# Loops of their own for the last periods of a fused attention and feed-forward kernel

**Profiler page.** The page is one execution under the profiler, slowest core; times in us unless marked ns, Lnnn a source line. Parts: engine busy times, 40 slices in busy tenths (PEclk is TensorE's granted clock), DMA queues, the critical chain, the costliest instruction groups (busy, mean ns, idle before and its releaser), DMA issues.

```text
span 1145.4 us, 22101 instructions; the slowest of 8 cores (1130.4 to 1145.4 us)
## 1 busy us (share of the span) xinstructions
PE 1020.7 (89%) x6806; PEld 487.2 (43%) x6806; DVE 712.2 (62%) x1367; ACT 407.4 (36%) x925; POOL 317.6 (28%) x550
## 2 busy tenths in 40 slices
PE   0599999999999999999795849899988999999993
PEld 0244444444444444444342323344445444444441
DVE  2454788999999999987686766622642512112653
ACT  1233454454454444445343411255145311111000
POOL 6021233333333333338353434002000032201110
PEclk9999999999999999999897978799989999999997
DMA  9993456555546455358858314201710099801311
GB/s 181 211 157 86 115 123 166 117 136 155 138 122 157 111 141 129 94 126 177 157 107 193 93 39 97 52 1 30 119 20 1 13 152 152 126 1 40 145 56 55
DMA packets 131311, 122.77 MB, mean 107 GB/s; under 512 B 98688, under 2 KB 98944, under 8 KB 131200
## 3 DMA queue, kind: packets, MB, share of 16 engines
q1 hardware_dynamic: 108768, 74.67, 26.4%
q0 software_dynamic: 22432, 46.69, 22.9%
HBM read 111.29 MB, written 21.05 MB: 116 GB/s over the span
## 4 chain that ended last, share of the span: by engine, by line
PE 79%; DVE 6%; DMA 4%; issue 4%; POOL 2%; ACT 2%; DVEq 1%; SPq 1%; ACTq 0%; POOLq 0%
PE pd L788 17%; PE ff L1042 13%; PE pd L779 9%; PE pd L755 8%; PE ff L1060 7%; PE fd L921 4%; PE fd L1024 2%; DMA oT<-oo 2%; PE fd L931 2%; DMA idpc<-c_idpc 2%; PE pat L800 2%; PE sc L976 1%; PE sc L981 1%; PE pS L838 1%; PE po L828 1%
## 5 line engine op out<-in xcount | busy, mean ns | idle before, releaser
L589 POOL TENSOR_SCALAR ee<-ee 128x512 bf16<-128x512 bf16 x128 | 90.6, 708 | 357.2 <-ACT ee L1644 357.1
L1042 PE MATMUL ff<-qT,w_sb 128*128 128x512 bf16 x704 | 153.2, 380 | 0.0
L1644 ACT ACTIVATE ee<-pd 128x512 bf16<-128x512 f32 x128 | 76.5, 597 | 192.6 <-PE pd L788 188.5
L755 PE MATMUL pd<-wo,oT 128*128 128x512 bf16 x512 | 127.9, 395 | 12.4 <-DMA oT<-oo 12.4
L788 PE MATMUL pd<-xT,wq 128*128 128x512 bf16 x512 | 123.7, 385 | 7.7 <-DVE qT L1219 6.0
L788 PE MATMUL pd<-xT,wk 128*128 128x512 bf16 x512 | 122.3, 382 | 0.3 <-issue 0.3
L779 PE MATMUL pd<-wv,xT 128*128 128x512 bf16 x512 | 120.9, 380 | 0.6 <-DVE qT L1219 0.4
L1042 PEld LDWEIGHTS ff<-qT,w_sb 128*128 128x128 bf16 x704 | 69.0, 98 | 83.0 <-issue 1.1
L1430 DVE TENSOR_TENSOR act<-ff,sil 128x512 bf16<-128x512 f32 x44 | 30.3, 691 | 114.3 <-PE ff L1042 114.3
L1231 DVE TENSOR_TENSOR at_sb<-pat,triu 128x768 bf16<-128x768 f32 (+1 forms) x96 | 82.1, 855 | 6.0 <-PE pat L800 6.0
L755 PEld LDWEIGHTS pd<-wo,oT 128*128 128x128 bf16 x512 | 50.7, 100 | 76.3 <-issue 21.0
(11 more groups left out here) (167 smaller groups left out, 1631.8 us busy)
## 6 DMA issues: line engine op xcount, KB each, us to landing
w_sb<-w POOLq DMA_DIRECT2D x66, 256.0 KB, 6.9
x_sb<-x_in SPq DMA_DIRECT2D x32, 512.0 KB, 5.1
xr<-x_in SPq DMA_DIRECT2D x32, 512.0 KB, 6.6
out<-xr SPq DMA_DIRECT2D x32, 512.0 KB, 5.5
wq<-awq POOLq DMA_DIRECT2D x8, 256.0 KB, 23.0
wk<-awk POOLq DMA_DIRECT2D x8, 256.0 KB, 25.0
wv<-awv POOLq DMA_DIRECT2D x8, 256.0 KB, 42.3
wo<-awo POOLq DMA_DIRECT2D x8, 256.0 KB, 53.3
```

The source lines that it names most:

```text
L589: e.tensor_scalar(ee[:, m % 3, :], ee[:, m % 3, :], 1.0, 0.0, ALU.min, ALU.max).then_inc(g_min, 1)
L755: r = e.matmul(dst[:], oT[:, k * 128:(k + 1) * 128], wo[:, k, half * 512:half * 512 + 512], start=(k == 0), stop=(k == 7))
L1042: r = e.matmul(dst[:, i, :], w12[:, w % W12_SLOTS, k, :], qT[:, b, k, :], start=(k == 0), stop=(k == 7))
L1644: e.activation(ee[:, m % 3, :], ring_bank(key)[:], ACT.Exp).then_inc(a_exp, 1)
```

**Starting point.**

| what | us |
|---|---|
| median of 3 runs (lowest, highest) | 1147.69 (1146.36, 1156.21) |
| the profiled execution, its time | 1146.93 |
| its span in the profile, slowest core | 1145.4 |
| TensorE busy, of the span | 1020.7 (89%) |
| VectorE busy, of the span | 712.2 (62%) |
| ScalarE busy, of the span | 407.4 (36%) |
| mean granted TensorE clock, slowest core | 0.961 |
| score of the last tile turned by TensorE, at | 666.46 |
| last row maximum of the first sequence ended, at | 728.8 |

**Computes.**

```
x  = x + LN(linear_attention(LN(x)))          # 16 heads of 64, phi = elu + 1, running state S += k v^T
    q, k, v = phi(h Wq), phi(h Wk), h Wv;  o_t = q_t S_t / max(q_t z_t, eps);  out = o Wout
y  = LN(x);  scores = y @ w_router;  idx = top 512 tokens by score
sel = y[idx];  h = rmsnorm(sel)
q, k, v = h Wqkv;  att = softmax(causal(q k^T / 8));  sel2 = sel + (att v) Wout
z  = sel2 + (silu(h2 W1) * (h2 W2)) W3,  h2 = rmsnorm(sel2)
x  = x + LN(y with z in the rows idx)
```

**Patch.** Periods 32 to 38 leave the common loops and get loops of their own on TensorE, VectorE and ScalarE.

- The results of tiles 27 to 31 are transposed by TensorE into a bank of the ring (8 matmuls of 128x128) and copied to `oT` by ScalarE, instead of by DMA.
- Each of these periods takes three projections of the selected tokens, 20 in all, instead of eight in all. Three more stand between the picks as before, the last one before the transposed maxima; the loop of the maxima has none.
- TensorE's order in a period: transposes, first attention round, both output products, second round, a projection, third round, a projection, the next tile's first scores, a projection.
- VectorE's order: the mask of the next tile's first round comes at the end of the period instead of the beginning, the counting of earlier tiles after the second round, the normalisation of a round directly followed by the next mask.

```
-    return [FIRST_QKV[i] for i in ((0,), (1,), (2,), (3,), (4, 5), (6, 7), ())[u - NTI]]
+    return FIRST_QKV[3 * (u - NTI):min(3 * (u - NTI) + 3, LAST_QKV)]      # LAST_QKV = 20
...
+    for u in range(NTI, NPER):                                          # order of the ring of banks
+        g, w = dense_of(u), u - LAG_W
+        if w < NTI:
+            order += [("ot", w), ("wo", w, 0), ("wo", w, 1)]
+        order += g
...
# queue of DMAs                                                          # OT_PE = NTI - LAG_W = 27
-                if 0 <= w < NTI:
+                if 0 <= w < OT_PE:
                     o_transpose(w)
...
# TensorE
+            def o_transpose(w):
+                e.wait_ge(v_norm, 3 * w + 3)
+                claim(("ot", w))
+                dst = ring_bank16(("ot", w))
+                for p in range(8):
+                    r = e.matmul(dst[:, p * 128:(p + 1) * 128], oo[:, p * 128:(p + 1) * 128], identb[:],
+                                 start=True, stop=True, is_transpose=True)
+                r.then_inc(p_xt, 1)
...
+            for u in range(NTI, NPER):
+                j, w, y = u - LAG_J, u - LAG_W, u - LAG_Y
+                g = dense_of(u)
+                now = j < NTI
+                if w < NTI:
+                    o_transpose(w)
+                if now:
+                    attend(j, 0)
+                    scores(j, 1)
+                if w < NTI:
+                    out_product(w, 0)
+                    out_product(w, 1)
+                if now:
+                    attend(j, 1)
+                if y < NTI - 1:
+                    score_row(y)
+                if now:
+                    scores(j, 2)
+                for key in g[0:1]:
+                    dense(key)
+                if now:
+                    attend(j, 2)
+                for key in g[1:2]:
+                    dense(key)
+                if j + 1 < NTI:
+                    scores(j + 1, 0)
+                for key in g[2:3]:
+                    dense(key)
...
                 pick_tokens(1, 4 * i, 4, pS[0][:, 32:40], False)
                 if i < 3:
-                    dense(FIRST_QKV[8 + i])
+                    dense(FIRST_QKV[LAST_QKV + i])
             max_scores(0, 0, 2)
             for p in range(1, 8):
-                g = beside_max(p)
-                for key in g[0:1]:
-                    dense(key)
                 max_scores(0, p, 0)
-                for key in g[1:2]:
-                    dense(key)
                 max_scores(0, p, 1)
                 max_scores(0, p, 2)
             dense(FIRST_QKV[23])
...
# VectorE
+            mask(NTI - LAG_J, 0)
+            for u in range(NTI, NPER):
+                j, w, z, y = u - LAG_J, u - LAG_W, u - LAG_Z, u - LAG_Y
+                now = j < NTI
+                if now:
+                    normal(j, 0)
+                    mask(j, 1)
+                if z < NTI:
+                    residual(z)
+                if now:
+                    normal(j, 1)
+                    mask(j, 2)
+                if z < NTI:
+                    score_product(z)
+                if y < NTI - 1:
+                    row_copy(y)
+                    count_earlier(y)
+                if now:
+                    normal(j, 2)
+                if j + 1 < NTI:
+                    mask(j + 1, 0)
+                if y < NTI - 1:
+                    count_own(y)
+                if w < NTI:
+                    ao_stats(w)
...
# ScalarE
+            def o_copy(w):
+                e.wait_ge(p_xt, XT_PE + w - OT_PE + 1)
+                e.wait_ge(p_wo, 2 * w)
+                e.copy(oT[:], ring_bank16(("ot", w))[:]).then_inc(a_xt, 1)
...
+            for u in range(NTI, NPER):
+                j, w, z = u - LAG_J, u - LAG_W, u - LAG_Z
+                g = dense_of(u)
+                if w < NTI:
+                    o_copy(w)
+                if z < NTI:
+                    ao_rstd(z)
+                    x1_square(z)
+                if w < NTI:
+                    ao_copy(w, 0)
+                    ao_copy(w, 1)
+                if z < NTI:
+                    second_rstd(z)
+                for key in g[0:1]:
+                    evacuate(key)
+                if j < NTI:
+                    state_copy(j)
+                for key in g[1:3]:
+                    evacuate(key)
```

More of the change, by code:

```diff
@@ L36 @@
 XT_PE = 8
+OT_PE = NTI - LAG_W
 SW = 5
@@ L61 @@
 FIRST_QKV = [(kind, 0, p) for p in range(8) for kind in ("fq", "fk")] + [("fv", 0, g) for g in range(8)]
+LAST_QKV = 20
 def dense_of(u):
@@ L85, in ring_order @@
     order = [("xt", n) for n in range(4)]
-    for u in range(NPER):
+    for u in range(NTI):
         g = dense_of(u)
@@ L121, in ffn_order @@
     return order
-def beside_max(p):
-    first = (0, 11, 13, 15, 17, 19, 21, 22, 23)
-    return FIRST_QKV[first[p]:first[p + 1]]
 def second_qk(p):
@@ L136, in select_ring @@
 def select_ring():
-    order = FIRST_QKV[8:] + [("nt", 0)] + [("h1", 1, t) for t in range(4)]
+    order = FIRST_QKV[LAST_QKV:] + [("nt", 0)] + [("h1", 1, t) for t in range(4)]
     for p in range(1, 8):
@@ L406, in ring_read @@
                 return a_xt, key[1] + 1
+            if kind == "ot":
+                return a_xt, XT_PE + key[1] - OT_PE + 1
             if kind == "wo":
@@ L750, in out_product @@
                     e.wait_ge(ld_wo, 128)
-                e.wait_ge(tr_o, 16 * (w + 1))
+                if w < OT_PE:
+                    e.wait_ge(tr_o, 16 * (w + 1))
+                else:
+                    e.wait_ge(a_xt, XT_PE + w - OT_PE + 1)
                 claim(("wo", w, half))
@@ L1244, in normal @@
                 e.drain()
-                if rnd == 0 and j:
+                if rnd == 0 and 0 < j <= OT_PE:
                     e.wait_ge(tr_o, 16 * j)
+                elif rnd == 0 and j:
+                    e.wait_ge(p_xt, XT_PE + j - OT_PE)
                 e.tensor_tensor(oo[:, 128 * pairs[0]:128 * pairs[0] + 64 * nh].rearrange(
@@ L1765, in scalar_program @@
                     evacuate(key)
-            for key in FIRST_QKV[8:22]:
+            for u in range(NTI, NPER):
[17 more added lines that the diff above has]
+                    evacuate(key)
+            for key in FIRST_QKV[LAST_QKV:22]:
                 evacuate(key)
```

**Forecast.** It took DMA transpose waits to bound the periods, with no engine full, and TensorE's projections to pace the maxima, VectorE idling 13.6 us. 1147.7 - 2 (periods) - 11.7 (maxima) = 1134 us, range 1124 to 1146.

**Outcome.** Faster: a run takes 1.2% less time than it did.

The changed kernel takes 1136.95 us (median of 12 runs) against 1149.53 us before (12 runs): the ratio is 0.9877, with a 95% interval of 0.9847 to 0.9908, or 14 us (11 to 18 us) at the old time. The ratio leaves out executions in which the cores of a die ran slower at a lower granted clock, the medians do not, so it is not quite their quotient.

The account below looks back on a forecast made before the run.

Parts of the forecast that it names:

- 11.7 us from the stage of the row maxima: Stage of the maxima: twelve projections leave it, VectorE's 13.6 us of waiting mostly goes, saving 11.7 us.
- the granted clock might fall: Stage of the maxima: few matmuls are left, so some waits return and 11.7 us is taken instead of 13.6.
- The term of the periods: Periods from 32 on: without DMA transposes, and with the last score later, they gain about 2 us in sum.
- 14 us for each full period: Four full periods: about 14 us expected for each, against 18 and 14 before.
- the price of a projection: TensorE in the periods: three projections instead of one or two, at 1.9 us each.
- some 13 us of work: One period: some 13 us of TensorE work, and as much of VectorE's with its pauses.
- the last score 2 us later: End of the periods: ScalarE evacuates projections before the last tile's statistics, so the last score comes about 2 us later.
- stages behind keep their lengths: Stages behind the row maxima: claimed to keep their lengths, with no gain or loss.

**Why the prediction was right, and where its terms were not.**

The forecast was 1134 us, made of 2 us from the periods and 11.7 us from the stage of the row maxima; 1136.95 us was measured, 14 us under the kernel before by the ratio.

The main cause was forecast: the twelve projections that left the stage of the row maxima. With them between the score products VectorE stood idle for 13.6 us of that stage; without them for 2.7 us, and the stage shrank from 42.3 to 31.4 us on the median core, 10.9 us against the 11.7 us predicted. With the projections put back alone, everything else of the change kept, the stage took 42.4 us and the kernel 1147.1 us, 0.9983 of the kernel before. The prediction did not count on all 13.6 us, because the granted clock might fall with few matmuls left. That was right as well: it was 0.50 through the whole stage, and 2.3 us of VectorE's waiting for score products remained.

That saving shows in the kernel's time only together with the new periods, which take in the projections without growing. With the transposes given back to the DMA alone the kernel took 1148.8 us, 0.9987 of the kernel before, although the stage of the maxima was as short as in the changed kernel: the periods were 6.5 us longer at the median, up to 13 us on single cores. At the median that is about half of the 12 us lost; the rest is not traced. With either of the two put back about 2 us of the gain were left, within the noise of the measurement; together they give 14.

The closeness of the forecast is partly luck. In the profiled executions the periods and the counting behind them gained 4.5 us more than it said, and two stages that it left alone lost 5.2 us.

The term of the periods was mis-sized. The prediction took 14 us for each full period and a gain of 2 us up to the last score's counting; the periods and the counting gained 6.5 us (57.5 + 20.1 to 49.6 + 21.5 us). Counted from a tile's last normalisation to the next tile's, the full periods took 14.5, 12.7, 12.9 and 12.9 us at the median of the cores, where before they had taken 12.5, 16.4, 18.1 and 14.0 us. One step of the estimate that was off is the price of a projection: 1.9 us, as its row shows, but the rows' spans overlap and the engine starts the next thing after 1.74 us, some 0.5 us less for three. To the some 13 us of work that it counted for either engine it added about 1 us of pauses; in the full periods after the first both engines were over 90% busy. That fewer projections would have made the periods shorter is not so: with eight instead of twenty they took 51.1 instead of 49.6 us. VectorE, at 11 to 12 us of work in 13, held TensorE up for 9.1 us where the projections had been, and with these waits the granted clock was 0.89 in the periods, where it had been 1.00.

The new VectorE sequence, to which the prediction gave no term of its own, brought nothing that shows: with the old sequence put back alone the four stages from the periods to the row maxima summed up to 122.5 us as with the new one, and the kernel took 0.9910 of the time before, its interval overlapping that of the change.

Behind the periods, the prediction put the last score 2 us later after the last output product, because ScalarE evacuates projections first. It came 2.3 us later (12.9 us after that product at the median, 10.5 before), and about 1 us of that was ScalarE's: it took up the last tile's statistics 1.07 us after they were there, where it had been 0.09 us. The choice of the tokens, which the prediction left alone, took 1.8 us more. The trace shows the last score's row waiting 3.27 us for TensorE, behind two projections, which had waited 2.37 us for a bank that ScalarE still had to evacuate behind the last tile's statistics. This is not the whole account: with the projections put back the row did not wait, and the choice took 19.9 us all the same, against 20.0. On single cores of the kernel before it took 17.8 to 20.1 us. What the 1.8 us come from stays open, and moving those projections behind the score was not tried.

The step that failed is "stages behind keep their lengths". The exponentials of the second sequence, which the change does not touch, took 67.0 to 80.0 us on the cores instead of 66.2 to 68.5. On the two cores with 80.0 us the granted clock stayed at 1.2 GHz for some 50 us after the row maxima, and one of the two was the slowest core; on the cores with 67.0 us it stayed there for some 10 us. With 48 longer matmuls put among the products of this stage, the clock was back within some 10 us on all cores and none took more than 73.1 us, the extra work included. So the low clock is shown to make the long stage. In other executions it was the same: a core with a mean clock of 0.955 or less was the slowest in 8 of 11 executions of the changed kernel and in one of 30 of the kernel before. Why the clock returned early on all eight cores of the profiled execution before, and late on some after, is open. The wait ahead of the stage is not the reason: with it filled with matmuls the clock fell some microseconds later and the stage still took up to 78.2 us.

**What to carry to other kernels.**

When matmuls stand between steps that another engine waits for, look for a stage in which that other engine sets the pace, and do them there, in TensorE's idle time. The profile shows both sides as idle time with its releaser: here 13.6 us of VectorE waiting for TensorE in the stage that the projections left, and 9.1 us of TensorE waiting for VectorE in the periods when the projections were put back. The move pays only once the receiving stage has no other wait that the added work would queue behind; here that was the transpose by DMA. Price matmuls by the distance from start to start (1.74 us here, against a span of 1.90), and a transpose by DMA by its worst landing in that stretch (12.4 us here, against 3.1). When the metric is the slowest of eight cores, look at each stage on every core: a median that moves by 3 us can hide a core that moves by 13.

**What the runs showed of the hardware that was not expected.**

A busy TensorE can stay at the lower clock. On core 6 of the changed kernel TensorE was busy for 6.00 us of each stretch of 6 us from 830 to 866 us, without a wait, and the granted clock was 0.50 in all of them; the same products ran at 1.00 on core 4 from 836 us on, where the engine was busy 5.77 us of 6. The durations bear the records out: the 20 matmuls that weigh the values with one set of exponentials took 1.26 us at 0.50 and 0.76 us at 1.00. With two matmuls of 128 rows and 256 columns ahead of each score product the low stretch ended within some 10 us on all cores; on two of them the clock fell once more, for 3.4 us. What decides how long it stays low is not shown.

The page "TensorE: Matmul & The Clock Gate" of the Trainium skill, section "Part 1: The HAM clock gate (the "warmup" mystery)", lists 1.2 GHz as the clock of an idle engine and 2.4 GHz as that of a busy one. The traces agree on the two levels (0.50 and 1.00) and disagree on the busy engine, as core 6 shows (6.00 us busy of 6 at 0.50); the measurement decides.

A DMA transpose of 128x1024 numbers of two bytes took 3.1 us at the shortest. Among loads of weights and rows it took up to 14.6 us (tile 25 on core 2, with the transposes given back to the DMA). Eight matmuls and a copy by ScalarE did the same in 0.61 and 1.02 us in each full period of the changed kernel.
